# Group means of a binarised FFN's weights subtracted by one VectorE instruction a matrix instead of five

## The chip, the cores and the metric

One Trainium2 chip, one program on its 8 cores, no traffic between cores. The metric is the device time in microseconds of the slowest core in one execution; several executions give a median.

## The reference, cut to what matters

Two transformer blocks run over 16 images of 16 x 16 tokens with 96 channels. Each has a layer norm, an attention part and an FFN. The first block's FFN uses weights binarised by groups of output features:

```
gs = n_out // 5
for g in range(5):
    wg = W[g*gs:(g+1)*gs]
    z  = wg - wg.mean()
    Wb[g*gs:(g+1)*gs] = sign(z)
h   = gelu(quantize(x @ Wb1.T + b1))
out = quantize(h @ Wb2.T + b2)
```

W1 has 384 rows (output features) of 96, so its groups are of 76 rows; W2 has 96 rows of 384, so its groups are of 19. The change touches only the line `z = wg - wg.mean()` for the two matrices. All that needs the signs comes later: first the attention of three images runs.

## The kernel before, in words

Five cores carry three images each, the other three carry the sixteenth. A core does all of its images' work: the attention of block one (pieces named a_...), its FFN (a_y1, gelus, w2m), then block two (c_...). Every engine has its own instruction stream, whose order is written out by hand in PLAN_PE, PLAN_ACT, PLAN_DVE, PLAN_POOL and PLAN_SP: a word such as `a_mx0.0` is a piece and the image it works on. Pieces of different engines are tied by semaphores alone, so a piece waits for what it names and everything behind it on its engine waits too.

The weights stand transposed in SBUF, with output features along the free axis: w1 is 96 partitions x 384, w2 is 128 partitions x 3 x 96. Both lie in one packed load (in_ffn) in the tile `hidden`, which is why the profile shows `hidden` for both. The group sums are made on VectorE (weights_1, L670; in weights_2, L678), summed over the partitions by a matmul with a matrix of ones (sums_1, sums_2), scaled to means (L675, L688) and taken off in place: L682 in weights_2 for W1, L691 in weights_3 for W2, five instructions each. ScalarE then takes the signs (signs_1 at L1129, signs_2). The semaphore `weights` counts: signs_1 waits for 8, signs_2 and PSUM bank 2's next user (a_xt.2) for 13, sums_2 for 3, which is reached ahead of the subtractions.

VectorE's order around the two places is:

```
weights_1.0 a_ss.0 a_nw.0 a_qn.0 weights_2.0 a_r1.0 a_ss.1
a_lo.0 a_nw.1 a_qt.0 a_qn.1 weights_3.0 a_mx0.0 a_xn.2 a_r1.1 bias_8.0 a_mx1.0 a_nx.0
```

By lines: a_r1 is L755, a_ss L713 to L715, a_lo L762, a_nw L730 to L737, a_qt L767, a_qn L746, a_mx L780, a_xn L634, bias_8 L697 to L699, a_nx L772 and L773. ScalarE makes a_hi (L1173) for a_r1, a_mid (L1179) for a_lo, and table_2 (L1112) for bias_8. TensorE's order in the stretch is a_qkv.1, eight warm-up matmuls (L1384), a_tk.0 (the first L1468), sums_2, a_tq.0 (the second L1468), six warm-ups, a_s0.0, table_2 (hy and hidden in), conv_weights, a_s1.0. The attention's bias goes its own way there: a small table is made by two matmuls and two ScalarE pieces, SyncE writes it to DRAM and reads it back in eight pieces (bt_trip, L443; bt_scratch, hy), and TensorE's table_2 waits for that.

Of the kernel before, what the change touches and what calls it, by code (L numbers as in the profile page):

```python
# [31 lines left out]
ALU = mybir.AluOpType  # L32
# [10 lines left out]
C = 96  # L43
# [8 lines left out]
MT = HID // P  # L52
GROUPS = 5
# [103 lines left out]
def size(shape):  # L157

    n = 1
    for k in shape:  # L160
        n *= k
    return n
# [12 lines left out]
def build_program(nc, A, out):  # L175
    ctx = ExitStack()
    with ctx:
        def sb(name, shape, dt=F32):
            return ctx.enter_context(nc.sbuf_tensor(name, shape, dt))
# [15 lines left out]
        for pack, parts in PACKS.items():  # L195
            from_ = 0
            for name, rows_, shape in parts:
                n = size(shape)
# [8 lines left out]
        w1, w1s, w2, b2, be2c = view["w1"], view["w1s"], view["w2"], view["b2"], view["be2c"]  # L207
# [22 lines left out]
        wmean = sb("wmean", [P, 2, GROUPS])  # L230
# [89 lines left out]
        def sem(name):  # L320
            if name not in made:
                made[name] = ctx.enter_context(nc.semaphore(name))
            return made[name]
# [291 lines left out]
        def _(dve):  # L615
            import math
            v = nc.vector
# [54 lines left out]
            def weights_2(i):  # L672

                dve.wait_ge(sem("pe_set"), 3)
                own.link(v.tensor_scalar(wmean[:, 0, :], ps[:, 2, 0:GROUPS], 1.0 / (HID // GROUPS * C), None, ALU.mult))  # L675
                gw = C // GROUPS
                w2g = w2[:, :, 0:GROUPS * gw].rearrange("p m (g n) -> p g m n", g=GROUPS)
                v.tensor_reduce(wsum[:, :], w2g, AX.XY, ALU.add).then_inc(sem("weights"), 1)  # L678
                g1 = HID // GROUPS
                for g in range(GROUPS):  # L680
                    cut = slice(g1 * g, g1 * g + g1)
                    v.tensor_scalar(w1[0:C, cut], w1[0:C, cut], wmean[0:C, 0, g:g + 1], None, ALU.subtract).then_inc(sem("weights"), 1)  # L682

            def weights_3(i):

                dve.wait_ge(sem("pe_set"), 4)
                gw = C // GROUPS
                own.link(v.tensor_scalar(wmean[:, 1, :], ps[:, 2, 0:GROUPS], 1.0 / (gw * HID), None, ALU.mult))  # L688
                for g in range(GROUPS):
                    cut = slice(gw * g, gw * g + gw)  # L690
                    v.tensor_scalar(w2[:, :, cut], w2[:, :, cut], wmean[:, 1, g:g + 1], None, ALU.subtract).then_inc(sem("weights"), 1)  # L691

            def bias_8(i):

# [365 lines left out]
            def cols_of(n):  # L1060
# [3 lines left out]
                          gm2=gm2, gx2=gx2, gr2=gr2, qs2=qs2, clip2=clip2, x2=x2, c_st=c_st, c_xn=c_xn, c_cs=c_cs, c_cn=c_cn, c_hat=c_hat,  # L1064
                          c_q2c=c_q2c, c_on=c_on, c_x3=c_x3, c_gs=c_gs, c_pr=c_pr, c_gt=c_gt,
                          lscale_min=lscale_min, weights_1=weights_1, weights_2=weights_2, weights_3=weights_3, bias_8=bias_8)
            for u in range(2):
                pieces[f"a_mx{u}"] = lambda i, u=u: a_mx(i, u)
# [1000 lines left out]
```

## Time and profile before

| | us |
|---|---|
| median of 3 executions | 206.12 (205.73 to 206.41) |
| the profiled execution, its own time | 205.01 |
| its span on the slowest core (core 5) | 203.2 |
| spans of the eight cores | 201.0 to 203.2 |
| busy: TensorE / VectorE / ScalarE / GpSimd | 174.6 / 121.8 / 109.0 / 38.5 |
| VectorE instructions | 329 |

The page and the trace show the slowest core unless another is named. The span is from a core's first to its last instruction; the execution's own time is 1.8 us longer. In rows of the timeline the first number is the start in us from the span's start, the second the duration from the first start to the last end of the merged instructions; in square brackets stands how long the engine had been idle and what released it.

### The profile page before, as it was taken

Reading aid. Unit: us, or ns where it says so; the run is one execution under the profiler, and the core shown is the slowest. Engines: PE = TensorE matmul, PEld = TensorE weight load, DVE = VectorE, ACT = ScalarE, POOL = GpSimd, SP = SyncE. Lnnn points to the kernel's source line nnn. Section 1 sums busy time; section 2 is a strip of 40 time slices with the busy share of each in tenths; the row PEclk is TensorE's granted clock in tenths of the full one; section 3 lists DMA queues with packets and bytes.
Section 4 is the critical chain, followed back from the end, with each engine's and each line's share of the span. In section 5 each row is a group of like instructions: output and inputs, shape, how many; then the busy total and the mean of one; then the engine's idle time right before and its main releaser. Section 6 shows DMA issues by size and latency. Waiting matters only on the chain.

```text
span 203.2 us, 4787 instructions; the slowest of 8 cores (201.0 to 203.2 us)
## 1 busy us (share of the span) xinstructions
PE 174.6 (86%) x1922; PEld 120.2 (59%) x1922; DVE 121.8 (60%) x329; ACT 109.0 (54%) x182; POOL 38.5 (19%) x130
## 2 busy tenths in 40 slices
PE   8769779697877976979989988789789999999993
PEld 3345346475565563969856554335537787578883
DVE  4689797765437857436397769908804983033321
ACT  2336466756436331254326634695499569853830
POOL 4530040009111002431402000000100401041320
PEclk9967999999999999999999999999999999999999
DMA  5943800000000000000000000000000000000000
GB/s 117 228 155 55 300 3 5 3 3 5 0 3 3 0 0 2 3 0 0 3 0 0 3 0 0 3 0 0 5 0 5 0 0 19 3 0 3 19 0 19
DMA packets 3185, 4.92 MB, mean 24 GB/s; under 512 B 1230, under 2 KB 2524, under 8 KB 3164
## 3 DMA queue, kind: packets, MB, share of 16 engines
q1 hardware_dynamic: 2876, 4.36, 7.6%
q8 instruction: 15, 0.25, 0.5%
q10 hardware_dynamic: 288, 0.27, 0.4%
q14 instruction: 6, 0.05, 0.1%
HBM read 4.32 MB, written 0.31 MB: 23 GB/s over the span
## 4 chain that ended last, share of the span: by engine, by line
PE 57%; DVE 15%; ACT 13%; issue 5%; DMA 5%; SPq 2%; POOL 2%; DVEq 0%; ACTq 0%; POOLq 0%
PE ps L1375 49%; ACT prob L1323 5%; DVE nmax_c L973 4%; PE ps L1468 3%; DMA bt_scratch<-hidden 3%; PE ps L1391 2%; DMA hy<-bt_scratch 2%; PE ps L1384 2%; SPq L443 2%; DVE nmax_a L780 2%; ACT stacks_t L1189 1%; ACT stacks_t L1184 1%; DVE stacks L772 1%; ACT hx L1195 1%; DVE wprod L964 1%
## 5 line engine op out<-in xcount | busy, mean ns | idle before, releaser
L973 DVE TENSOR_REDUCE nmax_c<-ps 128x4 f32<-128x1024 f32 x18 | 21.3, 1218 | 12.8 <-PE ps L1375 12.7
L1375 PE MATMUL ps<-stacks_t 64*64 64x64 bf16 (+1 forms) x432 | 17.4, 222 | 5.7 <-DVE nmax_c L973 1.9
L1323 ACT ACTIVATE prob<-ps 128x1024 f32<-128x1024 f32 x18 | 17.7, 1037 | 5.3 <-PE ps L1375 5.3
L1384 PE MATMUL ps<-onesb 128*128 128x512 bf16 x68 | 18.8, 410 | 0.7 <-DVE gam L838 0.4
L1375 PE MATMUL ps<-we,hidden 128*128 128x96 f32 x144 | 19.2, 280 | 0.0
L1375 PE MATMUL ps<-turned_x,we 128*128 128x256 f32 x72 | 18.7, 388 | 0.0
L1375 PEld LDWEIGHTS ps<-we,hidden 128*128 128x128 f32 x144 | 17.4, 191 | 2.2 <-issue 1.9
L1375 PEld LDWEIGHTS ps<-stacks_t 64*64 64x64 bf16 (+1 forms) x432 | 8.1, 103 | 17.5 <-issue 7.4
L1468 PE MATMUL ps<-identb,stacks 128*128 128x128 bf16 x216 | 15.3, 221 | 1.9 <-DVE stacks L773 1.7
L1468 PEld LDWEIGHTS ps<-identb,stacks 128*128 128x128 bf16 x216 | 12.7, 99 | 5.5 <-issue 4.0
L1375 PEld LDWEIGHTS ps<-turned_x,we 128*128 128x128 f32 x72 | 12.5, 190 | 2.4 <-issue 1.1
L1353 ACT ACTIVATE hidden<-ps 128x512 f32<-128x512 f32 x18 | 10.4, 597 | 6.3 <-PE ps L1375 6.2
L517 POOL TENSOR_SCALAR veps_c<-mv_c 128x2 f32<-128x2 f32 x6 | 1.3, 221 | 59.7 <-DVE mv_c L629 59.6
L1375 PE MATMUL ps<-conv,xpp 128*128 128x96 f32 x108 | 12.4, 275 | 0.1
L1375 PEld LDWEIGHTS ps<-conv,xpp 128*128 128x128 f32 x108 | 12.3, 192 | 0.3 <-issue 0.3
L1384 PEld LDWEIGHTS ps<-onesb 128*128 128x128 bf16 x68 | 6.6, 104 | 8.5 <-issue 2.2
L1375 PE MATMUL ps<-hat,sample 32*128 32x256 f32 x108 | 11.2, 397 | 0.3 <-DVE wprod L964 0.3
L964 DVE TENSOR_TENSOR wprod<-ps,hy 128x1024 f32<-128x1024 f32 x6 | 7.3, 1223 | 4.6 <-PE ps L1375 4.6
L1375 PE MATMUL ps<-prob,va 128*32 128x256 f32 x144 | 9.6, 385 | 0.1
L1375 PEld LDWEIGHTS ps<-hat,sample 32*128 32x128 f32 x108 | 7.5, 184 | 2.9 <-issue 1.0
L1057 DVE SCALAR_TENSOR_TENSOR u_hid<-ps,gates,u_hid 128x96 f32<-128x96 f32 x18 | 4.6, 309 | 5.2 <-PE ps L1375 5.2
L780 DVE TENSOR_REDUCE nmax_a<-ps 128x12 f32<-128x768 f32 x6 | 5.6, 954 | 2.4 <-PE ps L1375 2.4
(260 smaller groups left out, 330.0 us busy)
## 6 DMA issues: line engine op xcount, KB each, us to landing
we<-in_we SPq DMA_DIRECT2D x1, 768.0 KB, 5.5
sample<-in_sample SPq DMA_DIRECT2D x1, 672.0 KB, 10.2
hidden<-in_ffn SPq DMA_DIRECT2D x1, 577.5 KB, 7.4
we<-in_we SPq DMA_DIRECT2D x1, 576.0 KB, 6.4
conv<-in_conv SPq DMA_DIRECT2D x1, 545.0 KB, 9.0
hy<-bt_scratch SPq DMA_DIRECT2D x8, 42.4 KB
x_all<-in_x SPq DMA_DIRECT2D x3, 96.0 KB, 3.4
out<-u_hid SPq DMA_DIRECT2D x3, 96.0 KB, 1.6
```

What stands on the lines that cost most here:

```text
L443: sp.dma_start(ebraw[rj * 8:rj * 8 + 8, :, 0:7 * 15 + 8], src).then_inc(sem("bt_moved"), 16)
L772: own.link(v.tensor_copy(stacks[:, i, 0, :, TOP], n))
L780: v.tensor_reduce(dst, src, AX.X, ALU.max, negate=True).then_inc(sem("a_mx"), 1)
L964: v.tensor_tensor(wprod[:, i % 2, :, 2 * j:2 * j + 2, :], across, down, ALU.mult).then_inc(sem("c_w"), 1)
L973: v.tensor_reduce(dst, src, AX.X, ALU.max, negate=True).then_inc(sem("c_mx"), 1)
L1057: v.scalar_tensor_tensor(acc[:, i, t, :], ps[:, 2, cols_of(2 * t + e)], gates[:, i % 2, t, 2 * h + e:2 * h + e + 1], so_far, ALU.mult, ALU ...
L1323: a.activation(prob[:, k % 4, :], flat(4 + 2 * (k % 2), 1024), ACT.Exp, scale=float(HD) ** -0.5).then_inc(sem("c_exp"), 1)
L1353: a.activation(hidden[:, 2 * k:2 * k + 2, :].rearrange("p m n -> p (m n)"), ps[:, k % 2, :], ACT.Gelu).then_inc(sem("c_h"), 1)
L1375: return m.matmul(o, l, r, start=start, stop=stop)
L1384: m.matmul(ps[:, bank, :].rearrange("p (r n) -> p r n", n=P), onesb[:], every, start=True, stop=True)
L1391: ins = m.transpose(ps[:, bank, cols(t)], src[:, t, :], ident[:])
L1468: ins = m.transpose(psb[:, bank + t, cols(p)], two, identb[:])
```

## The change

For each matrix the five `tensor_scalar` subtractions, each with one mean as a scalar per partition, become one `tensor_tensor` whose second operand is the row of five means, repeated along the group (and for W2 along its three blocks too). The one instruction adds 5 to the semaphore, so that every count that others wait for is reached as before. No order, no other instruction and no load is touched.

```diff
                 g1 = HID // GROUPS
-                for g in range(GROUPS):
-                    cut = slice(g1 * g, g1 * g + g1)
-                    v.tensor_scalar(w1[0:C, cut], w1[0:C, cut], wmean[0:C, 0, g:g + 1], None, ALU.subtract).then_inc(sem("weights"), 1)
+                grouped = w1[0:C, 0:GROUPS * g1].rearrange("p (g n) -> p g n", g=GROUPS)
+                v.tensor_tensor(grouped, grouped, wmean[0:C, 0, :].to_broadcast([C, GROUPS, g1]), ALU.subtract).then_inc(sem("weights"), GROUPS)
...
                 own.link(v.tensor_scalar(wmean[:, 1, :], ps[:, 2, 0:GROUPS], 1.0 / (gw * HID), None, ALU.mult))
-                for g in range(GROUPS):
-                    cut = slice(gw * g, gw * g + gw)
-                    v.tensor_scalar(w2[:, :, cut], w2[:, :, cut], wmean[:, 1, g:g + 1], None, ALU.subtract).then_inc(sem("weights"), 1)
+                grouped = w2[:, :, 0:GROUPS * gw].rearrange("p m (g n) -> p m g n", g=GROUPS)
+                mean = wmean[:, 1, :]
+                every = bass.AP(mean.tensor, mean.offset, [mean.ap[0], [0, MT], mean.ap[1], [0, gw]])
+                v.tensor_tensor(grouped, grouped, every, ALU.subtract).then_inc(sem("weights"), GROUPS)
```

## Rows read from the trace of the kernel before

**Rows 1.** The spans of three of the eight cores, with the granted TensorE clock
```profile
core 1: 202.5 us, clock 0.983
...
core 5: 203.2 us, clock 0.981
core 6: 202.2 us, clock 0.988
```
**Rows 2.** The chain that ended last on core 5, from 8 us: start, us, what
```profile
8.88 5.51 DMA bt_scratch<-hidden
...
18.32 4.00 DMA hy<-bt_scratch
...
24.03 1.01 ACT biast L1112 x4
...
25.06 0.56 DVE bias_hm L697
...
29.77 0.28 DVE stacks L773
```
**Rows 3.** The same chain on core 6
```profile
15.40 0.84 DVE hidden L682 x5
...
21.66 0.72 DVE hidden L691 x4
...
28.80 0.28 DVE stacks L773
```
**Rows 4.** Timeline of core 5, VectorE: the subtractions and what follows them
```profile
14.89 0.92 DVE L682 TENSOR_SCALAR hidden<-hidden,wmean 96x76 f32<-96x76 f32 x5
...
15.73 0.62 DVE L755 TENSOR_TENSOR prob<-prob,stacks 128x192 f32<-128x192 f32 x2
...
19.66 0.96 DVE L767 COPY stacks_t<-ps 128x1536 bf16<-128x1536 bf16 x1
20.53 0.55 DVE L746 TENSOR_TENSOR prob<-prob,rn 128x384 f32<-128x384 f32 x1
21.00 0.15 DVE L688 TENSOR_SCALAR wmean<-ps 128x5 f32<-128x5 f32 x1
21.19 0.90 DVE L691 TENSOR_SCALAR hidden<-hidden,wmean 128x57 f32<-128x57 f32 x5
22.00 0.94 DVE L780 TENSOR_REDUCE nmax_a<-ps 128x12 f32<-128x768 f32 x1
...
25.06 0.56 DVE L697 TENSOR_SCALAR bias_hm<-biast 128x768 bf16<-128x768 f32 x1 [1.18 <-ACT biast L1112]
25.54 0.55 DVE L698 TENSOR_SCALAR biast<-biast 128x768 f32<-128x768 f32 x1
```
**Rows 5.** Timeline of core 5, TensorE ahead of L767, and GpSimd
```profile
14.31 3.62 PE L1384 MATMUL ps<-onesb 128*128 128x512 bf16 x8
...
18.79 0.83 PE L1468 MATMUL ps<-identb,stacks 128*128 128x128 bf16 x12
...
22.46 1.54 PE L1375 MATMUL ps<-hy,hidden 64*128 64x384 f32 x4 [1.24 <-DMA hy<-bt_scratch]
...
28.02 1.64 POOL L511 TENSOR_TENSOR bias_low<-biast,bias_hm 64x768 bf16<-64x768 f32 x1 [15.85 <-ACT bias_hm L1118]
28.11 1.63 DVE L772 CAST stacks<-nmax_a 128x24 bf16<-128x24 f32 x1
```
**Rows 6.** Timeline of core 6, the pieces that bound VectorE's start at L762 and L697
```profile
16.71 0.94 ACT L1179 CAST stacks<-prob 128x384 bf16<-128x384 f32 x2
...
17.59 0.62 DVE L762 TENSOR_TENSOR stacks<-prob,stacks 128x192 bf16<-128x192 f32 x2
...
21.36 1.56 PE L1375 MATMUL ps<-hy,hidden 64*128 64x384 f32 x4
...
22.96 1.00 ACT L1112 ACTIVATE biast<-ps 128x256 f32<-128x256 f32 x4 [0.31 <-PE ps L1375]
...
24.10 0.55 DVE L697 TENSOR_SCALAR bias_hm<-biast 128x768 bf16<-128x768 f32 x1
```

## The prediction

> **What bounds the kernel now.** The metric takes the slowest of eight cores, so I read the spans first. The two slowest stand at 203.2 and 202.5 us, core 6 at 202.2 [rows 1], and the fastest 2.2 us below the slowest, though all cores run the same program. Next I read the chain of waits of each core up to 40 us. On all of them it passes through the same place: VectorE's bias_8 (L697), then L773, the last step of a_nx.0. From the end of L773 to the end of the span it is 203.2 - 30.05 = 173.15 us on core 5 and 202.2 - 29.08 = 173.12 us on core 6 [rows 1 to 3]. So the last 173 us are the same, and what a core is late by is decided before L697. For an early saving the question is therefore: what brings VectorE to L697, and on which core?
>
> Two kinds of core show. On core 5, the slowest, the chain is the bias table's trip: SyncE's write to DRAM lands 5.51 us after the table is ready, the eight reads follow, and the last lands 4.00 us after its issue; then come table_2 on TensorE and its tanh on ScalarE [rows 2, 5]. VectorE arrives early and idles 1.18 us ahead of L697 [rows 4]. The subtractions are not on that chain. On core 6 VectorE itself is the chain, with the subtractions in it [rows 3], and L697 starts with no idle time [rows 6]. Cores 0, 2 and 7 look like core 6 and end sooner; cores 1 and 4 wait at L697 as core 5 does, and core 3 lies between.
>
> **The change, term by term.** W1: the five instructions take VectorE from 14.89 to 15.73, where L755 starts: 0.84 us [rows 4]. The new one works on 96 x 380 f32, two sources in SBUF, one of them a broadcast. The nearest row has just that form: L746, 128x384 f32, lasts 0.55, and the next instruction starts 0.47 after it (20.53 to 21.00) [rows 4]. Price 0.47, saving 0.37. W2: from 21.19 to 22.00, 0.81 us [rows 4]; the new one has 285 elements. Bounds: a 192-element instruction is half of L755's pair, started 0.27 apart from the next (15.73 to about 16.27, for two), and L746 has 0.47; in between by elements, 0.27 + 0.20 x 93/192 = 0.37. Saving 0.44. Together 0.81 us of VectorE. The widest bounds are a price of 0.27 each (savings 0.57 and 0.54) and, for the rest, no saving at all, 0.84 and 0.81. Against more than that stands that L746's broadcast in runs of 8 costs no more than L755's plain operand; W2's runs are of 19.
>
> There is a case against the edit in the same rows. L698, a 128x768 f32 instruction with one source, lasts 0.55, as long as the 384 elements with two sources [rows 4]: the new form moves elements at half the rate. The gain comes only from four fixed costs fewer a matrix. The Trainium skill says this in "VectorE: DVE Perf Modes", section "The perf-mode tier table (the rule you actually need)": fp32 tensor_scalar runs at twice the rate of fp32 tensor_tensor. By that rate alone the change would lose some 0.2 us on W1; the row of L746, with its fixed part, says it gains, and I go by the row.
>
> Nothing else is added: semaphore counts 8 and 13 are reached as before, sums_2 waits for a count ahead of the subtractions, and SP's, POOL's and TensorE's queues hold what they held. signs_1, signs_2 and a_xt.2 come microseconds behind.
>
> **Where the 0.37 goes on core 5.** a_r1.0 and a_ss.1 follow it early, but a_qt.0 (L767) starts at 19.66, as a_tq.0 on TensorE ends, 18.79 + 0.83 = 19.62 [rows 4, 5]. TensorE is held there by the eight warm-up matmuls, which fill 14.31 to 17.93 [rows 5]; it does not come sooner. Gain at L767: 0.02 at most. Then the 0.44 of W2 reaches a_mx0.0 and all up to L697, where VectorE waits for L1112's end at 25.04, moved by nothing. Idle ahead of L697 grows from 1.18 to about 1.6 us. Gain in the span: 0.
>
> **Where it goes on core 6.** After W1 all moves by 0.37 up to a_lo.0: L762 at 17.22. Its second half needs the second half of ScalarE's a_mid, done at 16.71 + 0.94 = 17.65, and so starts at 17.67 instead of 17.86 (17.59 + 0.27) [rows 6]. What is left at L767 is 0.19. W2 adds 0.44: VectorE is ready for L697 at 24.10 - 0.63 = 23.47. But table_2 on TensorE stands behind a_s0.0, which needs L767's output, so it and L1112 move by only 0.19: from 22.96 + 1.00 = 23.96 to 23.77 [rows 6]. L697 starts at 23.79 instead of 24.10. Gain 0.31 us; the wait that takes over is L1112's.
>
> **The sum.** In the profiled execution core 5 keeps 203.2 us and core 6 goes to 201.9, so the own time of 205.01 stays. That time is 1.1 us under the median of the runs shown, 206.12 [the table above]; their slowest core, which no trace shows, was later still, and a core is late by its loads. I carry the difference over: 206.12 - 0 to 0.05, called 206.1. About 0.3% (0.62 us) is what a measurement of this kernel can tell from no change; even the whole 0.81 would be 0.4%.
>
> **The rivals.**
> - The slowest core is of core 6's kind: 206.12 - 0.31 = 205.8. For it: four of eight cores are, and core 6 is second to third. Against: the slowest is not, nor is core 1 at 202.5. The sign differs, but it is within 0.3%.
> - The whole 0.81 arrives, 205.3: neither the half of a_mid, nor the warm-ups, nor table_2 holds. For it only that VectorE is the chain on core 6 [rows 3]; against it the limits above: L1112 ends only 0.14 us ahead of L697's start, and a_mid 0.21 ahead of L762's second half. Faster.
> - The loads fall otherwise. Eight VectorE instructions fewer shift the code and its fetches, and the bias table's trip starts and lands at other moments. The place is the landing of hy ahead of table_2, where core 5 stands still for 1.24 us [rows 5]. The price is what executions of one kernel differ by, 205.01 to 206.41, so half of it either way: 206.8, or 205.4. It decides as soon as the slowest core's hy lands over 0.62 us later. For it: the spans' 2.2 us come from nothing else. Against: no load or issue is changed, and a median evens it out.
> - The new instructions are dear, because something holds them. VectorE's L772, 24 elements wide, lasts 1.63 us and ends with GpSimd's L511, which runs from 28.02 to 29.66 [rows 5]: a VectorE instruction can be held that long. On core 5 this decides only if both together take over 0.84 + 0.81 + 1.18 = 2.83 us, 1.4 each. Against: GpSimd is idle for 15.85 us before L511 [rows 5]; there is nothing to be held by. Held for 1.64 each they would take 4.1 in all: 1.3 late, 207.4. The Trainium skill's "SBUF — State Buffer", section "SBUF: two separate sides", has the rule: the shared port pair is locked for a whole instruction, and it names VectorE operations with two SBUF inputs against GpSimd ones that read SBUF. The trace bears it out for L772 alone.
> - The edit does not do what it says (the five stay five): 206.1.
>
> **How the numbers follow.** Forecast 0.57, core 6's kind 0.22, whole gain 0.05, loads later 0.08, loads sooner 0.05, held 0.02, no edit 0.01. Faster: 0.05 + 0.05 = 0.10. Slower: 0.08 + 0.02 = 0.10. Same: 0.80. The forecast's own range is that of the runs, 205.7 to 206.4. The range is widened by the 0.31 of core 6's kind downward and by part of the loads' 0.7 upward: 205.4 to 206.7. Outside lie the whole gain, the loads' two ends and the held case, 0.2 in all.
>
> **What would show each step.** VectorE has 321 instructions, and L682's and L691's place one each: 0.55 and 0.45 us long, the next starting 0.47 and 0.37 later. On a core where L697 waits for L1112 with L767 behind TensorE, the idle time before L697 is some 0.4 us longer than the trip alone gives; on cores of the other kind L697 now waits 0.3 us for L1112 where it waited for nothing. L762's second half waits for a_mid. From L773's end to the span's end it is 173.1 us again. The forecast is wrong if the slowest core's L697 comes earlier by more than 0.3 us with its hy landing unmoved, or if the 173.1 us change.

## The result, and the profile after

| | before | after |
|---|---|---|
| median of the comparison, us | 205.83 (22 runs) | 206.32 (22 runs; lowest 205.56) |
| ratio after/before, 95% interval | | 1.004 (1.002 to 1.0059) |
| the profiled execution, own time / span, us | 205.01 / 203.2 | 205.97 / 204.2 |
| mean of the eight spans, us | 201.8 | 203.1 |

The kernel became slower, by 0.4%. One of the 22 executions before (220.59 us) was in the chip's slower state; the ratios here and below leave such executions out, so they aren't the quotients of the medians beside them. The time of 206.32 lies inside the range that was given, but the forecast was no change, and the reasons for it missed something: this is a slower kernel, not an unchanged one. The page of the kernel after begins like this.

```profile
span 204.2 us, 4780 instructions; the slowest of 8 cores (202.1 to 204.2 us)
...
PE 176.5 (86%) x1922; PEld 122.0 (60%) x1922; DVE 121.2 (59%) x321; ACT 109.0 (53%) x182; POOL 38.5 (19%) x130
```

The eight instructions fewer are there. Next come the spans and clocks of its cores, beside [rows 1].

```profile
core 0: 202.5 us, clock 0.981
core 1: 203.1 us, clock 0.990
core 2: 202.2 us, clock 0.983
core 3: 204.2 us, clock 0.972
core 4: 202.9 us, clock 0.979
core 5: 202.1 us, clock 0.989
core 6: 204.0 us, clock 0.972
core 7: 203.5 us, clock 0.972
```

**The early part is as forecast.** These are VectorE and ScalarE on core 4 of the kernel after, which answer to [rows 4, 6].

```profile
14.57 0.54 DVE L681 TENSOR_TENSOR hidden<-hidden,wmean 96x380 f32<-96x380 f32 x1
...
16.52 0.77 DVE L762 TENSOR_TENSOR stacks<-prob,stacks 128x192 bf16<-128x192 f32 x2
...
20.62 0.46 DVE L691 TENSOR_TENSOR hidden<-hidden,wmean 128x285 f32<-128x285 f32 x1
20.99 0.95 DVE L780 TENSOR_REDUCE nmax_a<-ps 128x12 f32<-128x768 f32 x1
...
22.03 1.00 ACT L1112 ACTIVATE biast<-ps 128x256 f32<-128x256 f32 x4 [0.31 <-PE ps L1375]
...
23.06 0.56 DVE L697 TENSOR_SCALAR bias_hm<-biast 128x768 bf16<-128x768 f32 x1 [0.18 <-ACT biast L1112]
```

L681 lasts 0.54 us (forecast 0.55), L691 0.46 (0.45), and L780 starts 0.37 after L691, as priced. The L762 pair lasts 0.77 instead of 0.62, because its second half waits for a_mid. L697 now waits for L1112, 0.18 us here. Behind L773, some 5 us later, the forecast had taken everything as unchanged.

**What came late.** Behind L773 VectorE has 254 instructions, and the idle time ahead of just one of them differs on all eight cores by more than 0.04 us: VectorE's first piece of block two, c_xn.0 (L926), the layer norm's scaling. It waits for GpSimd's L518. First the timeline of core 5 before.

```profile
77.04 0.42 DVE L910 SCALAR_TENSOR_TENSOR x_all<-y,qs,x_all 128x192 f32<-128x192 f32 x1
77.49 0.42 DVE L626 BATCH_NORM_STATS2 stats_c<-x_all 128x6 f32<-128x96 f32 x2
...
78.58 0.71 POOL L518 TENSOR_TENSOR rstd_c<-veps_c,neghalf 128x2 f32<-128x2 f32 x1
...
79.40 0.57 DVE L926 TENSOR_SCALAR pad_c_xn<-x_all,mv_c,rstd_c 128x96 f32<-128x96 f32 x2 [0.84 <-POOL rstd_c L518]
...
79.88 0.48 PE L1391 MATMUL ps<-ident,pad_c_xn 128*128 128x128 f32 x2 [1.75 <-DVE pad_c_xn L926]
```

And the same of core 5 after.

```profile
77.14 0.71 POOL L518 TENSOR_TENSOR rstd_c<-veps_c,neghalf 128x2 f32<-128x2 f32 x1
...
78.33 0.57 DVE L926 TENSOR_SCALAR pad_c_xn<-x_all,mv_c,rstd_c 128x96 f32<-128x96 f32 x2 [1.21 <-POOL rstd_c L518]
...
78.80 0.48 PE L1391 MATMUL ps<-ident,pad_c_xn 128*128 128x128 f32 x2 [2.12 <-DVE pad_c_xn L926]
```

L518 ends at 79.29 before and L926 starts at 79.40, 0.11 later. After, L518 ends at 77.85 and L926 starts at 78.33, 0.48 later. The idle time is 1.21 on all eight cores after, 0.84 or 0.85 on all eight before. The profile names nothing else for which L926 waits. TensorE's idle time ahead of c_xt.0 grows by the same 0.37, from 1.75 to 2.12, and that is on the path that sets the end. From L773's end to the span's end, which I call the rest, it was 173.1 to 173.25 us on seven cores before; on core 1, whose clock had fallen at 23 to 27 us, it was 175.0. After, this row of core 5 gives 202.1 - (28.35 + 0.27) = 173.5, and core 0 gives 202.5 - 28.95 = 173.55.

```profile
28.35 0.27 DVE L773 TENSOR_TENSOR stacks<-nmax_a,stacks 128x24 bf16<-128x24 f32 x1
```

**A second cost, on some cores.** These are the windows of core 6 after; the columns are the stretch, its us, the busy time (and count) of TensorE, its weight loads, VectorE, ScalarE and GpSimd, then the granted clock, DMA share and GB/s.

```profile
76.00:80.00 4.00, 1.88 (x12) 0.95 (x10) 2.69 (x11) 0.00 (x0) 1.35 (x4) 1.00 0.00 2
80.00:84.00 4.00, 4.00 (x19) 2.84 (x17) 1.50 (x8) 1.48 (x6) 1.58 (x5) 0.57 0.00 0
```

And of core 5 after, in the same stretch.

```profile
80.00:84.00 4.00, 3.86 (x33) 3.58 (x31) 2.39 (x12) 1.52 (x6) 2.01 (x6) 1.00 0.00 0
```

On core 6 the granted clock is 0.57 on average from 80 to 84 us: for most of it TensorE ran at its lower level, 1.2 of 2.4 GHz, just behind the longer idle time and the thin work after it. It did 19 matmuls where core 5 did 33. Four cores (2, 4, 6, 7) show such a fall between 77 and 83 us, none in the trace before. On these four the rest is 174.75 to 174.85 us instead of 173.5, so the fall costs some 1.25 us. Below, "a fall at 77 to 83" is one that begins between 77 and 82 us.

A third thing stands apart from these: another fall of the clock, at w2m. On cores 1 and 3 after, w2m's 36 matmuls, at 68 to 75 us, take 5.86 us instead of the 4.23 of all other cores, and the rest is 175.2. This is core 3, the slowest:

```profile
68.97 5.86 PE L1375 MATMUL ps<-w2s,y 128*128 128x96 f32 x36 [0.46 <-ACT y L1234]
```

### The profile page after: what moved, and what is told of

Same layout as the page of the kernel before. It is cut to its first block, busy times and chain, and to the rows that moved or that the text cites. A ratio compares the mean times of both kernels' runs of the same rounds, so it can differ in the third digit from the quotient of the medians.

```text
span 204.2 us, 4780 instructions; the slowest of 8 cores (202.1 to 204.2 us)
## 1 busy us (share of the span) xinstructions
PE 176.5 (86%) x1922; PEld 122.0 (60%) x1922; DVE 121.2 (59%) x321; ACT 109.0 (53%) x182; POOL 38.5 (19%) x130
## 4 chain that ended last, share of the span: by engine, by line
PE 59%; DVE 16%; ACT 13%; issue 6%; POOL 4%; DMA 1%; DVEq 0%; ACTq 0%; POOLq 0%
PE ps L1375 48%; ACT prob L1323 5%; PE ps L1384 4%; PE ps L1468 4%; DVE nmax_c L973 4%; PE ps L1391 2%; DVE nmax_a L780 2%; ACT stacks_t L1189 1%; ACT stacks_t L1184 1%; DMA x_all<-in_x 1%; DVE stacks L772 1%; POOL rstd_a L518 1%; ACT hx L1195 1%; DVE wprod L964 1%; DVE stats_a L626 1%
## 5 line engine op out<-in xcount | busy, mean ns | idle before, releaser
L1240 ACT COPY cxt<-ps 128x256 f32<-128x256 f32 x3 | 1.1, 378 | 12.8 <-PE ps L1640 12.8
```

## The experiments

Two theories stood after this. **Place**: with eight instructions fewer, an instruction of c_xn.0 comes to lie behind a border between two blocks of VectorE's code, and fetching or switching costs 0.37 us there. **Timing**: the earlier end of the subtractions changes what meets what, and the lateness or the clock's falls come of that.

The expectations below call Place Theory B. In place of Timing they have two. Theory N is that the new instructions themselves make the later step late (by what they hold, or by the semaphore that jumps by five). Theory L is that there is no steady cost and only the loads fall otherwise. Theory C is that the clock's fall is a second cost, brought on by TensorE's longer idle time.

For Place I counted VectorE's instructions in the built program, from 0, each wait that is an instruction of its own included. c_xn.0's first instruction stands at 195 before and at 188 after: up to there the merge takes away seven.

### The kernel after again, and the kernel before again

No edit. The first is e1, the second e5.

> The changed kernel as it is, to see it beside the others on one chip. Seen so far in its profiled execution: VectorE's c_xn.0 (L926, after this change L926 too) starts 0.48 us after GpSimd's rstd_c is ready on every core, where it started 0.11 after it before the change; from the end of L773 to the end of the span it is 173.5 us on the cores that keep their TensorE clock and 174.8 to 175.2 on those whose granted clock falls to half for 3.4 us at 69 to 73 us or at 77 to 83 us. Theory B (code block): VectorE's instruction stream is eight shorter, so the border of a block of its code, which was crossed in x2.0 or c_st.0 behind a full queue, is now crossed at c_xn.0, where the engine has just waited, and the fetch is laid bare: 0.37 us. Theory N (the new form): something in the two tensor_tensor instructions themselves, a hold of a port or a semaphore that jumps by five, makes the later step late. Theory L (loads fall otherwise): no steady cost, the profiles differ by luck. B and N: ratio 1.003 to 1.005, 173.5 again on undisturbed cores, L926 0.48 behind GpSimd on all cores. L: ratio 1.000, 173.15.

Measured: 206.17 us (12 runs) against 205.93 of before, ratio 1.0026 (0.9993 to 1.0058). The idle time is 1.20 or 1.21 on all eight cores, and the rest is 173.5 on the five without a fall: the lateness is steady, so Theory L is out. The ratio alone would not say so, as its interval holds 1.000. Falls at 77 to 83 us: on two cores.

> The kernel before as it is, for what its runs show core by core. So far its one profiled execution showed no fall of the clock at 69 to 83 us on any of 8 cores. Theory B with C: L926 0.11 us behind GpSimd, 173.15 us from L773 to the end where the clock holds, no falls at 77 to 83 us. The falls at 69 to 75 us are not the change's: TensorE's work from 40 us to there is the same in both kernels, so they should turn up here too, on one or two cores of eight, 175.0 us from L773. If there are none at all in 16 cores seen, the change made those as well. Ratio 1.000.

Measured: 205.75 against 206.05, ratio 0.9984 (0.9958 to 1.001). Idle 0.84, no fall at 77 to 83. But three cores fall at w2m, where the first trace of before had none. TensorE on core 2, and its window from 70 us:

```profile
66.38 0.38 PE L1384 MATMUL ps<-onesb 128*128 128x512 bf16 x1
66.69 1.24 PE L1375 MATMUL ps<-hidden,onesm 1*128 1x192 f32 x6
...
68.39 5.86 PE L1375 MATMUL ps<-w2s,y 128*128 128x96 f32 x36 [0.46 <-ACT y L1234]
```

```profile
70.00:74.00 4.00, 4.00 (x24) 4.00 (x22) 1.13 (x4) 1.43 (x4) 0.00 (x0) 0.57 0.00 0
```

These cores have a rest of 174.8, the others 173.1 to 173.25. So the fall at w2m, which costs 1.65 us, is no part of the change: it comes and goes between executions of one program. In every execution shown here in which any core has it, the slowest core is one of them.

### Eight small instructions put back, ahead or behind

```diff
+        spare = sb("spare", [P, 8])
...
             def a_x1(i):
+                if i == 0:
+                    for k in range(8):
+                        v.memset(spare[:, k:k + 1], 0.0)
```

e2 has this in a_x1.0, a piece of VectorE's ahead of c_xn.0 and of its wait; e3 has the same eight in c_cs.0, a piece behind c_xn.0. Their work is the same; only the place of what lies between differs.

> The changed kernel with eight memsets of 128x1 on VectorE in a_x1.0, ahead of its wait for the projection, where VectorE idled 1.34 us. All of VectorE's instructions behind it stand in the stream where they stood before the change. Theory B: L926 starts 0.11 us behind GpSimd again, L773 to the end 173.15 us on cores whose clock holds, no fall of the clock at 77 to 83 us; ratio to the kernel before 0.998 to 1.000 (the early saving of at most 0.3 us is left). Theory N: the memsets change nothing, 0.48 and 173.5 stay, ratio 1.004. Theory L: ratio 1.000 whatever is added.

> The changed kernel with the same eight memsets in c_cs.0, behind c_xn.0 in VectorE's order and ahead of a wait of 1.8 us for TensorE. The stream up to c_xn.0 is that of the changed kernel. Theory B: L926 stays 0.48 us behind GpSimd, 173.5 us, falls of the clock at 77 to 83 us on about half of the cores, ratio 1.003 to 1.005. If memsets heal it here too, B is wrong and the number of instructions or their kind matters in another way. Theory N: the same 173.5. So this run tells B from a mere effect of adding memsets, and the one with eight ahead tells B from N.

VectorE's row of e2 (core 1), then of e3 (core 0):

```profile
77.27 0.57 DVE L930 TENSOR_SCALAR pad_c_xn<-x_all,mv_c,rstd_c 128x96 f32<-128x96 f32 x2 [0.84 <-POOL rstd_c L519]
```

```profile
77.53 0.57 DVE L927 TENSOR_SCALAR pad_c_xn<-x_all,mv_c,rstd_c 128x96 f32<-128x96 f32 x2 [1.21 <-POOL rstd_c L519]
```

Ahead (place 196), the lateness is gone on all cores, the rest is 173.1 to 173.25 us again on seven cores, and there is no fall at 77 to 83. The clock of core 6 fell at 22 to 29 us, at the place where core 1's did before. Behind (place 188), all stays: idle 1.21 or 1.22, a rest of 173.5 on the cores without a fall, three cores with the fall. Times: e2 205.97, ratio 1.001 (0.9974 to 1.0047); e3 206.14, ratio 1.0032 (1.0 to 1.0065). The two intervals overlap, so these times don't tell the versions apart; the rows of all 16 cores do. The merged instructions are in both, so Timing is ruled out, N with it. The ratio of e2 had been expected at 0.998 to 1.000: no gain is seen here even without the lateness.

### One instruction is enough

e10 has one of those memsets in a_x1.0 instead of eight, which puts c_xn.0 at place 189.

```diff
             def a_x1(i):
+                if i == 0:
+                    for k in range(1):
+                        v.memset(spare[:, k:k + 1], 0.0)
```

> The changed kernel with one memset of 128x1 ahead of a_x1.0's wait. Counted in the built program (waits that are instructions of their own included, from 0), c_xn.0's first instruction stands at place 195 before the change, 188 after it, 188 with eight memsets behind, 196 with eight ahead, 191 and 192 with one matrix changed, 187 with the ten kept. It was late only at 188; with it at 187 the second instruction of the pair, then at 188, was late. Theory B: the border lies ahead of place 188 in all of these, and costs where the instruction ahead of it is a wait that was really waited for. Here place 188 is c_xn.0's own wait for GpSimd and the border is crossed while GpSimd works: idle 0.84 us, L926 0.11 behind GpSimd, 173.15 us from L773 to the end, ratio 0.998 to 1.000. If one memset is not enough and 1.21 stays, the place is not what matters but some other effect of eight more.

```profile
77.05 0.57 DVE L930 TENSOR_SCALAR pad_c_xn<-x_all,mv_c,rstd_c 128x96 f32<-128x96 f32 x2 [0.84 <-POOL rstd_c L519]
```

That is core 2. One place on, and the 0.37 us are gone; the rest is 173.1 to 173.2 on six cores, and the other two fell at w2m. Time 205.66 against 205.5, ratio 1.0017 (0.9996 to 1.0038), where 0.998 to 1.000 had been expected: here too the merged form gains nothing that can be seen.

### One matrix at a time

e6 merges W1's five alone, e7 W2's five alone; c_xn.0 stands at 191 and 192.

```diff
-                for g in range(GROUPS):
-                    cut = slice(g1 * g, g1 * g + g1)
-                    v.tensor_scalar(...)
+                v.tensor_tensor(grouped, ..., ALU.subtract).then_inc(sem("weights"), GROUPS)
```

> Only W1's five subtractions are one instruction; W2's are five. VectorE's stream is four shorter. Theory B: the border of the block lies four instructions behind where it was, at or ahead of c_xn.0; L926 idles something from 0.84 (border still behind a full queue) to 1.21 us, the same as with only W2 changed. Theory N: the one of the two that carries the harm shows 1.21, the other 0.84. The subtraction itself 0.54 us, the next instruction 0.46 after its start, in place of 0.84.

> Only W2's five subtractions are one instruction. Theory B: L926 idles as long as with only W1 changed, to 0.03 us, for the stream is four shorter here too. Theory N: 1.21 us in just one of the two. The subtraction 0.46 us, the next instruction 0.37 after its start, in place of 0.81.

Measured, one execution each: e6 206.15, e7 204.38, beside 206.05 for before. Idle 0.84 or 0.85 and, on cores without a fall, a rest of 173.2 in both; no fall at 77 to 83. The two single times say nothing by themselves: e6's slowest core had a fall at w2m. Neither matrix alone brings the lateness; both together do.

### The ten kept, and as many instructions taken away elsewhere

e8 is the kernel before without the last Newton step of the three a_nw pieces (that part of the inverse norm of queries and keys is left out: nine instructions), plus one memset. Its c_xn.0 begins at 187.

```diff
-                own.link(...)    # nt = y * y
-                own.link(...)    # nt = nt * -0.5 * CUBIC**2 * s
-                own.link(...)    # y = (nt + 1.5) * y
```

> The kernel before, its ten subtractions kept, but eight VectorE instructions shorter elsewhere: the last Newton step of the three a_nw pieces (L734 to L736) is left out, nine instructions, and one memset of 128x1 put into a_x1.0. The norms of queries and keys are less exact in it. Theory B: L926 starts 0.48 us behind GpSimd (idle 1.21 us) though no tensor_tensor takes the means off, and from c_on.0 on all is late by 0.37. Theory N: idle 0.84 as in the kernel before. The time itself says little, as the step left out shortens the chains of all three images by up to 0.7 us each.

VectorE and TensorE on core 1:

```profile
78.75 0.73 DVE L927 TENSOR_SCALAR pad_c_xn<-x_all,mv_c,rstd_c 128x96 f32<-128x96 f32 x2 [0.84 <-POOL rstd_c L519]
79.23 0.63 PE L1392 MATMUL ps<-ident,pad_c_xn 128*128 128x128 f32 x2 [1.75 <-DVE pad_c_xn L927]
```

The expectation missed: the first of the pair (L927 here, L926 in the kernel before) isn't late. But the pair lasts 0.73 instead of 0.57 (0.72 on two of the eight cores). So its second instruction, which stands at 188, started 0.16 late, and the rest of core 0, the one core without a fall, is 173.3. So the lateness goes with place 188 and needs no merged subtraction. Four cores fell at 77 to 83 all the same, and five at w2m; the time of this one execution was 207.82.

### More warm-ups for the clock

e4 is the kernel after with three more warm-up matmuls ahead of c_xt.0.

```diff
-"c_xt.0": 9
+"c_xt.0": 12
```

> The changed kernel with three more warm-up matmuls ahead of c_xt.0 (12 in place of 9, 0.21 us each at full clock). L926 stays late by 0.37 us under B and N, but TensorE's idle time ahead of c_xt.0 is 1.5 us in place of 2.12. Theory C (the clock is the second half of the loss: the longer idle time ahead of c_xt.0 lets the granted clock fall on about half of the cores, for 1.2 to 1.3 us of span): no fall at 77 to 83 us, 173.5 us on all cores but those that fall in w2m at 69 to 73 us, ratio 1.000 to 1.003. If the falls at 77 to 83 us come from something else, they stay, ratio 1.004.

Core 0 of it:

```profile
78.53 0.57 DVE L926 TENSOR_SCALAR pad_c_xn<-x_all,mv_c,rstd_c 128x96 f32<-128x96 f32 x2 [1.21 <-POOL rstd_c L518]
...
79.01 0.48 PE L1391 MATMUL ps<-ident,pad_c_xn 128*128 128x128 f32 x2 [1.48 <-DVE pad_c_xn L926]
```

VectorE is late by the same 0.37, TensorE's idle time is 1.48, and no core falls at 77 to 83. The rest is 173.5 on the five cores without a fall. The time is 206.35, ratio 1.0029 (0.999 to 1.0067); in the profiled execution three cores fell at w2m. So two costs are told apart: the 0.37 stays without the falls, and the falls didn't come with the shorter idle time. For the falls that is 8 cores here against 9 of 24 without the three warm-ups; the spans under "The sum" below say the same.

e11 is e10 with two more warm-ups ahead of w2m.0, e12 the kernel before with the same two and nothing else.

```diff
-"w2m.0": 1
+"w2m.0": 3
```

> As with one ahead, and two more warm-up matmuls ahead of w2m.0 (3 in place of 1, 0.21 us each). TensorE waits 0.46 us for the first gelu behind them, so they cost at most 0.05 us. Theory C for the other place: the granted clock falls at 69 to 75 us on 3 of 8 cores of the kernel before and costs 1.65 us where it does, so it sets the slowest core in most executions; if the idle time and the thin one-row matmuls ahead of w2m bring it on, two warm-ups make it rarer: 0 to 1 of 8 cores, ratio 0.993 to 0.998, a version faster than both. If the falls there have another cause, as many stay and the ratio is that of one ahead alone.

> The kernel before with the same two warm-ups ahead of w2m.0. If they work, 0 to 1 of 8 cores fall at 69 to 75 us and the ratio is 0.994 to 0.999; the difference to the one with both edits is what the merged subtractions are worth once their side effect is gone, at most 0.3 us (0.15%). If not, ratio 1.000.

TensorE on core 1 of e12:

```profile
67.35 0.81 PE L1384 MATMUL ps<-onesb 128*128 128x512 bf16 x3
68.09 1.24 PE L1375 MATMUL ps<-hidden,onesm 1*128 1x192 f32 x6
69.36 4.23 PE L1375 MATMUL ps<-w2s,y 128*128 128x96 f32 x36
```

No core of e11 or e12 falls at w2m or at 77 to 83 us (in e11 three fall elsewhere, two of them at 23 to 27 us); in the other eleven profiled executions 20 of 88 cores fell at w2m. e12 takes 204.63 against 205.5, ratio 0.9966 (0.9944 to 0.9987): the fastest of the versions that were timed in several runs, and faster than both kernels. e11 takes 204.83, ratio 0.9986 (0.9957 to 1.0016), where 0.993 to 0.998 and a version faster than both kernels had been expected; that isn't shown for it. It was to be faster than e12 by up to 0.3 us and is 0.2 slower. Their intervals overlap, so whether the merged form is worth anything once its side effect is gone stays open.

## Why the prediction was wrong

**The step that failed** is "Nothing else is added", and with it "So the last 173 us are the same". The semaphore counts and the queues are as stated, but the place of every later instruction in VectorE's stream is not. The rest went from 173.15 to 173.5 us on cores without a fall, and to 174.8 where the clock fell at 77 to 83. That it had been the same on all cores before was too broad as well: on core 1 it was 175.0. Nor is what a core is late by always decided ahead of L697: in e5, the kernel before again, three cores fell at w2m, 1.65 us each, and the slowest was one of them. I had named such a change of the last 173.1 us as what would prove the forecast wrong, and it did.

**The rival "the loads fall otherwise"** held the right seed: "Eight VectorE instructions fewer shift the code and its fetches". It looked for the cost where the trace of before had its largest wait, at hy's landing, and called it luck that a median evens out. It is no luck: a fixed 0.37 us, at 77 to 80 us. The idle time is 1.20 to 1.22 on all 32 cores of the four executions with c_xn.0 at 188, and 0.84 or 0.85 on the 72 cores of the nine others.

**What it is made of.** The versions put c_xn.0 at 187, 188, 189, 191, 192, 195 and 196, and an instruction of it was late only where it stood at 188. Why that place costs nothing in the kernel before can be read in its rows above. At 188 there stands the first L626, which waits for no other engine: L910, 0.42 us long, is at work just ahead, and L626 follows 0.03 us behind its end. After, place 187 is the wait for L518, which really waits, and 188 is L926, so nothing covers the stop. The trace shows a transfer of code near it too: the DMA view of core 5 has one of 0.01 MB in 78 to 80 us on the queue whose kind is "instruction", here of the kernel after.

```profile
q14 instruction: 1, 0.01, 1.9%
```

Narrower windows give its start, first before (77.7 to 77.8 us), then after (78.9 to 79.0).

```profile
q14 instruction: 1, 0.01, 28.4%
```

```profile
q14 instruction: 1, 0.01, 37.0%
```

It moves with the place. Before, it starts 1.4 to 1.7 us ahead of c_xn.0 (24 cores of three executions with c_xn.0 at 195), after, 0.64 to 0.94 us behind its start (31 of the 32 cores with it at 188): each time shortly behind what stands at 188. So it marks the crossing. But L926 had started by then, at 78.33 on core 5, so L926 didn't wait for this transfer, and the 0.37 us aren't its duration. That the border of a code block lies ahead of 188 is inferred from the place and from this transfer; what the engine does in the 0.37 us isn't in the trace. The Trainium skill, "Runtime: NRT & Kernel Launch", section "Instruction fetch mechanics", says that the code is streamed in blocks and that crossing a boundary is mostly hidden. The trace agrees where an instruction is running ahead of the border, and shows 0.37 us where a real wait stands there.

**The sum.** Every core pays 0.37. In the three executions with both c_xn.0 late and nine warm-ups (after, e1, e3), 9 of 24 cores fell at 77 to 83, at 1.25 us each: 0.47 in the mean over cores. In the eight executions with c_xn.0's pair not late at all, none of 64 did. Together 0.84, where the mean of all cores' spans, over the timed executions (32 of before, 22 of after), went from 202.19 to 203.15 us, 0.96 more; other falls are in both means. The versions timed beside those 32 executions, 12 executions each, bear out both terms: 203.12 for e1 and 203.06 for e3, 202.68 for e4, where only the falls are gone, and 202.16 for e2, where the lateness is gone too. On the slowest core less arrives, probably because a fall at w2m, which both kernels have, often sets that one, which no run here separates: its median went from 203.95 to 204.55 us, 0.6 more.

**The early terms.** W1's 0.37 and W2's 0.44 of saving are confirmed to 0.01, and so is the place where they end. L697 waits 0.18 to 0.27 us on seven cores, forecast 0.3 on core 6's kind, and 0.91 on core 0. But the stage doesn't come measurably sooner for it. In the mean of eight cores L697 starts at 23.59 us before and 23.51 after, L773 at 28.12 and 28.22. Over the 24 cores of before, e5 and e12 and the 56 of the seven executions with both merged, L697 starts at 23.65 us in both, with some 0.15 us of scatter in that comparison. So the gain of 0.3 on cores of core 6's kind I can't show. The rival in which the whole 0.81 arrives is out, and so are the one with dear instructions (they last 0.54 and 0.46 us) and the one in which the five stay five (VectorE has 321 instructions).

**The range** held the time by its width alone, which was luck: no term of the sum stood for what happened. The chance of slower, 0.10, was too small: 0.08 of it stood beside a shift of code, and a shift of code was certain, though not what it would cost.

**Left open.** In e8 TensorE's idle time was 1.75 us, as in the kernel before, and yet four cores fell, with only the transposes' pair longer (0.63 instead of 0.48). So the idle time alone doesn't decide which cores fall, and what does wasn't found.

## What to carry to other kernels

Taking instructions out of a stream moves all that follows, so a border between two blocks of code can come to lie right behind a wait that really waits. Compare the idle time in front of each such wait before and after, on all cores: a step of the same size on all of them, with nothing new to wait for, points to this. One small instruction ahead of the wait took it away here. Where TensorE idles ahead of a stage, look at the granted clock there on all cores, not the slowest alone, as a fall comes and goes between executions; two or three warm-up matmuls in time that was idle anyway kept it away here.

## What I had not expected of the hardware

An instruction behind a real wait started 0.37 us later when it stood at place 188 of VectorE's stream, and not when it stood at 187 or 189. A fall of TensorE's clock can cost more than the idle time ahead of it: 0.37 us more of idle time (2.12 instead of 1.75) was followed by a fall that cost 1.25 us on 9 of 24 cores, and three more warm-ups (idle 1.48 us) by none on 8. Two more warm-ups at w2m, about 0.4 us of work in time that TensorE had idled, kept away on 16 cores a fall of 1.65 us that both kernels had.
